# Null attention: the output product of two key blocks issued in column halves

## The edit

The function for the output products takes a half of the 512 columns. Columns 0 to 255 of two key blocks are issued in the odd step, as before, and columns 256 to 511 in the even step that follows. The wait for the exponentials and the wait for the output bank stay with the first half, the signal that the probabilities are used moves to the second. A product whose columns all lie outside a half is left out of it, so the last diagonal pair of each chunk has work in the second half only. Only the first half sets the start flag.

```diff
-                def outputs(p, m):
+                def outputs(p, m, half):
                     c, kb0 = key_items[2 * m]
                     n = CHUNKS * p + ORDER.index(c)
-                    pe.wait_ge(exp_ready, p * 2 * ITEMS + 4 * m + 4)
-                    if kb0 == 0:
+                    if half == 0:
+                        pe.wait_ge(exp_ready, p * 2 * ITEMS + 4 * m + 4)
+                    if half == 0 and kb0 == 0:
                         if n > 0:
                             pe.wait_ge(oT_ready, n)
                         else:
...
                         begin = max(0, kb - PER_BANK * c) * P
-                        for par in range(2):
+                        first, end = max(begin, half * BANK // 2), (half + 1) * BANK // 2
+                        for par in range(2 if first < end else 0):
                             group = GROUP * (2 * par + kb % 2)
-                            mm = pe.matmul(bank[group:group + WIDE, OUT, begin:BANK], v[:, kb, 2 * p + par, :], probsT[:, i % NB, par, begin:BANK],
-                                           start=kb < 2, stop=kb >= PER_BANK * (c + 1) - 2, skip_group_check=True)
-                    mm.then_inc(weighted, 1)
+                            mm = pe.matmul(bank[group:group + WIDE, OUT, first:end], v[:, kb, 2 * p + par, :], probsT[:, i % NB, par, first:end],
+                                           start=kb < 2 and half == 0, stop=kb >= PER_BANK * (c + 1) - 2, skip_group_check=True)
+                    if half == 1:
+                        mm.then_inc(weighted, 1)
...
                     if h >= 3 and h % 2 == 1 and h - 3 < ALL:
-                        outputs((h - 3) // ITEMS, (h - 3) % ITEMS // 2)
+                        outputs((h - 3) // ITEMS, (h - 3) % ITEMS // 2, 0)
+                    if h >= 4 and h % 2 == 0 and h - 4 < ALL:
+                        outputs((h - 4) // ITEMS, (h - 4) % ITEMS // 2, 1)
```

## The program it belongs to

```python
scores = (jnp.einsum('bhqd,bhkd->bhqk', qs, ks_full) * sem_scale
          + jnp.einsum('bhqd,bhkd->bhqk', qg, kg_full) * geo_scale)
causal = jnp.tril(jnp.ones((t, t), dtype=bool))
mask = jnp.concatenate([jnp.ones((t, 1), dtype=bool), causal], axis=1)
scores = jnp.where(mask[None, None], scores, NEG)
probs = jax.nn.softmax(scores, axis=-1).astype(v.dtype)
out = jnp.einsum('bhqk,bhkd->bhqd', probs, v_full)
return out.transpose(0, 2, 1, 3).reshape(b, t, H * v_hd) @ wo
```

## The kernel as it stood

| | |
|---|---|
| time, median of 3 runs (lowest, highest) | 5543.31 us (5541.22, 5543.95) |
| profiled execution, its own time | 5536.21 us |
| its span | 5534.4 us |
| busy over the whole span: TensorE, VectorE, ScalarE, GpSimd | 86%, 64%, 58%, 27% |
| main loop of null attention | about 3198 to 3700 us |
| output products of null attention | 1280 matmul records, 272 to 1061 ns each |
| granted TensorE clock, whole program | 0.957 |

### Its profile

The page is one execution under the profiler, slowest core; times in us unless marked ns, Lnnn a source line. Parts: engine busy times, 40 slices in busy tenths (PEclk is TensorE's granted clock), DMA queues, the critical chain, the costliest instruction groups (busy, mean ns, idle before and its releaser), DMA issues. The chain is left out here.

```text
span 5534.4 us, 141016 instructions
## 1 busy us (share of the span) xinstructions
PE 4746.4 (86%) x55006; PEld 2931.1 (53%) x55006; DVE 3514.5 (64%) x7381; ACT 3184.6 (58%) x6362; POOL 1470.6 (27%) x1064
## 2 busy tenths in 40 slices
PE   6999999688898888978889668867999999996787
PEld 3349999556565555646556412224444444444554
DVE  4349999677574766747567477743655565554554
ACT  3348888556565655656556446652655555554554
POOL 0010000165463655646456200100000000003442
PEclk8999999899999999999999889978999999998999
DMA  0000000022121221212212100000000000002221
GB/s 23 15 20 0 0 0 0 36 55 68 52 61 52 64 74 44 61 52 66 65 51 61 58 21 19 13 13 7 3 3 3 3 3 3 3 1 62 68 57 48
DMA packets 100488, 181.59 MB, mean 33 GB/s; under 512 B 22401, under 2 KB 30032, under 8 KB 98757
## 3 DMA queue, kind: packets, MB, share of 16 engines
q1 hardware_dynamic: 100164, 176.95, 11.5%
HBM read 46.45 MB, written 4.19 MB: 9 GB/s over the span
## 5 line engine op out<-in xcount | busy, mean ns | idle before, releaser
L1076 PE MATMUL l1f_bank<-l1f_pack_a,l1f_x_tile 128*128 128x512 f32 x1152 | 602.3, 638 | 71.8 <-DVE l1f_turned_qk L967 38.0
L678 PE MATMUL rec_bank<-rec_state,rec_a 128*128 128x128 f32 x5280 | 619.8, 277 | 17.7 <-issue 9.6
L678 PEld LDWEIGHTS rec_bank<-rec_state,rec_a 128*128 128x128 f32 x5280 | 600.0, 192 | 35.0 <-ACT rec_state L727 18.1
L727 ACT ACTIVATE rec_state<-rec_inner 128x256 f32<-128x256 f32 x1320 | 529.4, 418 | 109.9 <-DVE rec_inner L769 85.1
L1780 ACT COPY ghost_probsT<-ghost_bank 128x512 f32<-128x512 f32 (+1 forms) x584 | 320.5, 556 | 434.4 <-PE ghost_bank L1730 432.4
L769 DVE TENSOR_TENSOR rec_inner<-rec_bank,rec_drive 128x256 f32<-128x256 f32 x1320 | 534.6, 421 | 42.1 <-PE rec_bank L678 23.3
L1812 DVE TENSOR_SCALAR_CACHE_REDUCE ghost_probs<-ghost_bank 128x512 f32<-128x512 f32 (+3 forms) x624 | 359.6, 616 | 242.3 <-PE ghost_bank L1721 242.3
L972 POOL TENSOR_TENSOR l1f_turned_qk<-l1f_turned_qk,l1f_rnorm 128x1024 f32<-128x1024 f32 x192 | 366.9, 1912 | 277.0 <-DVE l1f_turned_qk L967 209.6
L2249 ACT ACTIVATE null_probsT<-null_bank 128x512 f32<-128x512 f32 (+3 forms) x640 | 307.4, 533 | 191.7 <-PE null_bank L2133 184.3
L1730 PEld LDWEIGHTS ghost_bank<-ident,ghost_probs 128*128 128x128 f32 x2160 | 229.2, 141 | 321.6 <-issue 248.2
L1730 PE MATMUL ghost_bank<-ident,ghost_probs 128*128 128x128 f32 x2160 | 356.5, 287 | 43.8 <-DVE ghost_probs L1829 43.8
(11 more groups left out here) (420 smaller groups left out, 9503.7 us busy)
## 6 DMA issues: line engine op xcount, KB each, us to landing
l1f_v_window<-l1f_v SPq DMA_DIRECT2D x576, 128.0 KB, 2.3
l1f_v_window<-l1f_v SPq DMA_DIRECT2D x384, 64.0 KB, 2.0
l1f_pack_a<-in_l1f_pack_a SPq DMA_DIRECT2D x6, 2176.0 KB, 8.4
l3f_v_window<-l3f_v SPq DMA_DIRECT2D x64, 192.0 KB, 2.8
l3f_v_window<-l3f_v SPq DMA_DIRECT2D x64, 128.0 KB, 2.4
moe_pack<-in_l_pack SPq DMA_DIRECT2D x17, 257.0 KB, 2.7
l3f_v_window<-l3f_v SPq DMA_DIRECT2D x64, 64.0 KB, 2.0
l1f_pack_f<-in_l1f_pack_f SPq DMA_DIRECT2D x6, 601.0 KB, 3.9
```

The costliest lines, as they stand in the source:

```text
L678: mm = pe.matmul(bank[g][:, k * CUTS:(k + 1) * CUTS], a[:, j, :], left, start=(k == 0), stop=(k == GB - 1), skip_group_check=True)
L727: act.activation(group(state, g)[:, :, l, 1:], inner[g][:, :, :], ACT.Tanh).then_inc(state_ready[g], 1)
L1076: return pe.matmul(bank[:, to, :], x_tile[b][:, :], w_qkv[:, at + c * BANK:at + (c + 1) * BANK], start=True, stop=True)
```

## Timing with the edit

The edit saved 0.92% of the run time.

| | before | after |
|---|---|---|
| time, median of 4 runs (lowest, highest) | 5543.63 us (5541.22, 5546.15) | 5490.51 us (5487.56, 5494.20) |
| profiled execution, its own time | 5536.21 us | 5494.2 us |
| its span | 5534.4 us | 5492.4 us |
| main loop, first row maximum to last copy of the output bank | 3198.92 to 3696.37, 497.5 us | 3197.25 to 3643.30, 446.1 us |
| output products, matmul records | 1280 | 2304 |

The ratio is 0.9908 (95% interval 0.9896 to 0.9921): the changed kernel is 53 us faster, where 5519 us (24 us faster) was forecast.

What follows compares the result with a forecast made beforehand. The prediction took TensorE's order, with its 0.97 us block of output products, to hold the others up. About 0.2 us gained 128 times, 25 us, led to 5519 us, range 5499 to 5541.

Steps and rivals of the forecast that it cites:

- ScalarE's gap of 0.43 us: ScalarE's idle time in a 2.65 us pair of steps; forecast to close as the longest hold shrinks by 0.43 us.
- 0.2 us on each of 128 cut groups: Main loop, 16 split groups per head pair: about 0.2 us gained on each, about 25 us in all.
- no engine is full and the order on TensorE holds the others up: Between 3340 and 3400 us: TensorE busy 48.13 of 60 us, VectorE 46.59, ScalarE 40.86; TensorE's order delays the others.
- a half costs 0.54 us: Output products on TensorE: price of a half, read from the diagonal group with 256 and 128 columns.
- two halves cost 0.11 us more than a block: Output products on TensorE: 1.08 against 0.97 us, 128 times, 14 us in all, covered by TensorE's slack.
- two wide maxima on VectorE, about 2.4 us: Wide pair of steps with the gap closed: VectorE's possible bound, 1.2 us per maximum, against ScalarE's 2.22 us.
- up to 0.4 us where one maximum is narrow: Pairs of steps with one narrow row maximum: gain of up to 0.4 us of 2.65 us.
- nothing is gained at the chunk ends: Chunk ends: no gain, because the copy of the output bank and the shift chain order the work.
- The other side: TensorE bounds most steps, halves exceed 0.54 us, 14 to 24 us extra: about 5556 us; slower by over 0.2%: chance 0.12.

## Afterwards

### Why the prediction fell short

Some words first. The loop goes through 8 pairs of heads, 40 steps each; a step computes row-wise scores for VectorE's row maxima and transposed scores for ScalarE's exponentials. A hold is the time from the start of a group of matmuls to the start of the next. A wide step works on 512 keys and 512 columns. At the end of a chunk of 512 queries ScalarE copies the bank of output products, and the first products of the next chunk wait for that copy.

The main cause of the 53 us is the one that was forecast: a block of four output products kept TensorE for 0.97 us between two steps' scores, and ScalarE and VectorE ran dry behind it. Halves of 0.55 us, one in each step, let them run on. With both halves in one step, and so no shorter hold, the kernel took 0.9992 of the time before, and ScalarE's gap of 0.43 us in each pair of wide steps stayed; with the halves spread the gap is gone there (twelve exponentials in 6.84 us). The prediction failed in the size of the gain: it put 0.2 us on each of 128 cut groups, 25 us. The runs show 0.35 us (5.57 us for a head pair with 16 cut groups): 0.33 us for a group inside a chunk, and 0.40 us for the first group of a chunk, where it had expected nothing. In the profiles the loop up to the last row maxima was 40.3 us shorter.

Point by point:

- That no engine is full and the order on TensorE holds the others up: right. In the same 60 us of the loop TensorE's busy time rose from 48.13 to 54.85 us, VectorE's from 46.59 to 51.29, ScalarE's from 40.86 to 46.68, with the granted clock at 1.00 in both.
- That a half costs 0.54 us, because the four products run side by side: right, 0.55 us. With one key block in each step, all 512 columns wide, two products held TensorE 0.97 us, as long as four, and the kernel was 0.75% slower. The Trainium skill, TensorEngine Tiling, section "Key Properties", states that tiles of the array operate independently and in parallel; these two holds agree.
- That two halves cost 0.11 us more than a block and that this lies off the path: about right. Spread over two steps they held TensorE 2 x 0.55 = 1.10 us against 0.97 us. Back to back, in one step, they held it only 0.98 us. That the addition is covered by slack is seen from the whole alone: the kernel became faster.
- That with the gap closed a pair of wide steps is bound by two wide maxima on VectorE, about 2.4 us, so that 0.2 us is gained: this is the mis-sized term. The 1.2 us for one wide maximum were taken from durations, which overlap. From start to start a wide maximum took 1.14 us, two of them 2.27 us, in the kernel before already. Four exponentials on ScalarE took 2.22 us. So the wide pair of steps could fall, and fell, from 2.65 to 2.28 us, 0.37 us. The three engines are then so near to each other (TensorE's two wide steps of the changed kernel started 1.13 us apart, 3390.10 and 3391.23) that the runs do not tell which one bounds. The prediction itself named up to 0.4 us where one maximum is narrow, but put 0.2 us on all groups. With all groups but the first of each chunk cut, a head pair fell by 3.91 us, 0.33 us for each of its 12 cut groups.
- That nothing is gained at the chunk ends, where the copy of the output bank orders the work: wrong, though the sum counted 0.2 us for these groups too. The copy orders the work, but the products come behind it, on the path. With only the first group of each chunk cut (32 groups), a head pair at full clock fell by 1.59 us, 0.40 us for each, and the kernel was 0.29% faster (0.15% to 0.43%). In the change itself the four steps at chunk ends took 2.85, 3.08, 2.51 and 2.85 us before and 2.36, 2.65, 1.92 and 2.42 us after. The wait for the copy itself hardly shrank: 20.0 us before, 18.7 us after, summed over 31 times. What stands behind it is worth more still: with whole blocks, all issued one step later, no products of the next chunk stood behind that wait, and that kernel took 0.9952 of the time before without a shorter hold.
- The other side, that TensorE is the bound and the halves cost time: did not come true, the kernel is faster. But TensorE, busy 54.85 of 60 us, is now the fullest engine.

What stays open is the rest, 53 less 40.3 us. The interval of the ratio (44 to 58 us) leaves about 4 us of it at the least. In the two profiles the last 24 steps, after the last maxima, took 43.0 us before and 31.9 us after, and 25 us of them ran at half clock before. But the halves in those steps alone gave 1.0008 of the time before (0.9993 to 1.0022), so at most 4 us can be put down to them by themselves. Whether the change as a whole keeps the clock up in that stretch is not shown: each kernel has one profile, and the stretch took 32 to 43 us in the eight of them.

### What to carry to other kernels

Where an in-order engine feeds several others in turns, look for its longest block between two of its feeding instructions, and not only for its busy share: spreading the same work evenly can be worth the gap that the longest block opens, even at a small cost. Cut along the dimension that sets how long the block holds the engine; for the four products here, which run side by side, that was the number of columns and not the number of products. Behind a wait that lies on the path, work counts nearly in full (here 0.40 of 0.43 us): put there only what the next stage needs, and the rest a step later, if that step has slack. And before a second engine is named as the new bound, measure its work from start to start over several instructions; durations that overlap overstate it (here 2 x 1.2 us were reckoned for two maxima that hold VectorE 2.27 us).

### What the runs showed of the hardware

With only the first group of each chunk cut, TensorE's clock went to its lower level (0.50, 1.2 GHz) at the end of a chunk in four of six head pairs, though the engine was busy most of the time. One of them, in windows (busy PE, PEld, DVE, ACT, POOL, clock, DMA share, GB/s):

```profile
3490.00:3504.00 14.00, 12.34 (x122) 3.18 (x119) 11.85 (x13) 9.51 (x20) 0.00 (x0) 0.94 0.12 38
3504.00:3513.00 9.00, 7.79 (x62) 2.41 (x62) 4.41 (x7) 4.68 (x11) 0.66 (x3) 0.62 0.08 31
3506.00:3508.00 2.00, 2.00 (x14) 0.82 (x15) 0.00 (x0) 0.78 (x2) 0.00 (x0) 0.50 0.13 49
```

Just before, TensorE had waited 0.78 us for the copy of the output bank, and the half block behind that wait took 1.04 us, where it takes 0.62 us at full clock:

```profile
3505.93 1.04 PE L2158 MATMUL null_bank<-null_probsT,null_v 128*9 128x256 f32 x8 [0.78 <-ACT null_oT L2267]
```

The wait alone does not explain it: the kernel before waited 0.67 us for the same copy (at 3405.05) and kept a clock of 1.00 from 3300 to 3650 us. After its last maxima, though, its clock stood at the lower level from 3660 to 3685 us, with TensorE shown busy 20.19 of 25 us:

```profile
3660.00:3685.00 25.00, 20.19 (x104) 4.49 (x100) 1.14 (x3) 12.34 (x26) 0.00 (x0) 0.50 0.01 1
```

The Trainium skill, TensorE: Matmul & The Clock Gate, section "What's actually happening", states that the throttled clock is the default and that activity releases it. The first steps of the loop agree (0.50 from 3200 to 3230 us, then 0.97 from 3230 to 3300 us, with TensorE busy 57.66 of 70 us). The stretch above does not follow so simply: the engine was shown busy for most of it and the clock stayed low.
